# Values steps of two or three key tiles, with a merge table of their own, in a cross-attention and RWKV kernel

## The edit

A values step now takes two key tiles (four units) in the whole sequences and three key tiles (three units) in the halves. There are still six buffers, and every matmul and exp is the same. In the stream, a whole step's second pair of score units now stands behind the values step before it. The merge table is another one.

```diff
--- before.py
+++ after.py
@@ -41,7 +41,9 @@
 SET_BEFORE = (None, None, 0, 1, 1)
 REGION_BEFORE = (None, 0, 1, 2, 2)
 PE_V = (3, 4)
-WHOLE_PV = HALVED * QUADS * STAGES
+HALF_STAGES = STAGES // 2
+WHOLE_PV = HALVED * QUADS * HALF_STAGES
+WHOLE_UNITS = HALVED * QUADS * STAGES * 2
 WHOLE_OT = HALVED * QUADS
 ST_BANKS = 2
 UNIT_BANKS = 3
@@ -100,14 +102,30 @@
 
 def ot_of(p):
 
-    return p // STAGES if p < WHOLE_PV else WHOLE_OT + (p - WHOLE_PV) // (STAGES // 2)
+    return p // HALF_STAGES if p < WHOLE_PV else WHOLE_OT + (p - WHOLE_PV) // 2
+
+
+def exps_of(p):
+
+    return 2 if p < WHOLE_PV else HALF_STAGES
 
 
 def exp_units(p, i):
 
     if p < WHOLE_PV:
-        return [(2 * p + u, p % STAGES, (2 * u, 2 * u + 1)) for u in range(2)]
-    return [(2 * p + i, 2 * ((p - WHOLE_PV) % (STAGES // 2)) + i, range(4))]
+        return [(4 * p + 2 * i + u, 2 * (p % HALF_STAGES) + i, (2 * u, 2 * u + 1)) for u in range(2)]
+    n = HALF_STAGES * (p - WHOLE_PV) + i
+    return [(WHOLE_UNITS + n, n % STAGES, range(4))]
+
+
+def units_through(p):
+
+    return 4 * (p + 1) if p < WHOLE_PV else WHOLE_UNITS + HALF_STAGES * (p - WHOLE_PV + 1)
+
+
+def pv_of(n):
+
+    return n // 4 if n < WHOLE_UNITS else WHOLE_PV + (n - WHOLE_UNITS) // HALF_STAGES
 
 
 def quad_of(o):
@@ -149,14 +167,16 @@
 
 def exp_stream():
     out = []
-    for p in range(WHOLE_PV + QT * QUADS * STAGES // 2):
-        steps = 1 if p < WHOLE_PV else 2
-        out += [("exp", p, i) for i in range(steps)]
+    for p in range(WHOLE_PV + QT * QUADS * 2):
+        late = p < WHOLE_PV
+        out += [("exp", p, i) for i in range(exps_of(p) - late)]
         if p:
             out.append(("pv", p - 1))
         o = ot_of(p)
         if p and o != ot_of(p - 1) and o % 2 == 0:
             out.append(("unit", "oq", o // 2 - 1))
+        if late:
+            out.append(("exp", p, 1))
     return out + [("pv", p), ("unit", "oq", o // 2)]
 
 
@@ -164,19 +184,19 @@
     return [({"-": "post", "2": "pair"}.get(who, "unit"), n, b) for n, who in (TAIL_V if b in PE_V else TAIL)]
 
 
-ORDER = ("k5 q s q k q2 v m q m q m2 s m3 q m q m4 v m8 s2 m3 x m2 v m v m x m k2 m v m x2 m2 x2 m x2 m x m2 x2 m k3 x "
...
-         "43")
+ORDER = ("k5 q2 s k q2 s v q2 m5 q m2 q m5 v m7 s m3 k m2 k m x v x m2 v m k m k x2 m2 x m2 k x2 m x m2 s 0 x m x k x "
...
+         "3 42")
...
@@ -594,8 +614,8 @@
                             pe.wait_ge(v_ones, 1)
                     if first and o:
                         pe.wait_ge(oT_taken, o)
-                    pe.wait_ge(exp_done, 2 * p + 2)
-                    units = [u for i in range(1 if n_q == TQ else 2) for u in exp_units(p, i)]
+                    pe.wait_ge(exp_done, units_through(p))
+                    units = [u for i in range(exps_of(p)) for u in exp_units(p, i)]
                     for n, nt, heads in units:
                         moving = probs[n % UNITS_P][:].rearrange("p a n -> p (a n)")
                         for k, j in enumerate(heads):
@@ -832,7 +852,7 @@
                 if kind == "exp":
                     for n, _, _ in exp_units(*step[1:]):
                         if n >= UNITS_P:
-                            act.wait_ge(pv_done, (n - UNITS_P) // 2 + 1)
+                            act.wait_ge(pv_done, pv_of(n - UNITS_P) + 1)
                         act.wait_ge(st_ready, n + 1)
                         act_fn(probs[n % UNITS_P][:], pST[n % ST_BANKS][:], ACT.Exp, scale=1.0 / DH)\
                             .then_inc(exp_done, 1)
@@ -911,7 +931,7 @@
                         if b == 0 and i == 0:
                             act.wait_ge(v_ones, 1)
                         if b >= 2 and i == 0:
-                            act.wait_ge(pv_done, STAGES * QUADS * (b - 1))
+                            act.wait_ge(pv_done, HALF_STAGES * QUADS * (b - 1))
                         at = 2 * i * NH * VW
                         vn = Vn[b % 2][:, at:at + 2 * NH * VW].rearrange("p (a h d) -> p a h d", a=2, h=NH)
                         last = act_fn(vn[:, :, :, 0:DH],
```

## What the kernel has to compute

```python
q = (latents @ q_w + q_b).reshape(b, k_len, NH, DH)
kv = (h @ kv_w + kv_b).reshape(b, p + k_len, NH, DH, 2)
kmat, v = (kv[..., 0], kv[..., 1])
attn = jnp.einsum('bkhd,bnhd->bhkn', q, kmat) / DH
attn = jnp.where(full_mask[:, None, None, :], attn, -jnp.inf)
attn = jax.nn.softmax(attn.astype(jnp.float32), axis=-1).astype(q.dtype)
attn_out = jnp.einsum('bhkn,bnhd->bkhd', attn, v).reshape(b, k_len, H)
...
out = jax.nn.gelu(out @ mlp_w1 + mlp_b1) @ mlp_w2 + mlp_b2
return out + residual
```

## Baseline

| | |
|---|---|
| time, median of 2 runs | 474.25 us (474.14 to 474.35) |
| the profiled execution's own time | 474.91 us |
| span in its profile | 473.1 us |
| granted TensorE clock, mean | 0.975 of full speed |
| busy: PE, PEld | 429.4 us (91%), 282.8 us (60%) |
| busy: DVE, ACT, POOL | 341.9 us (72%), 228.5 us (48%), 108.9 us (23%) |
| exps (L837) | 192, 104.9 us busy |
| values matmuls (L603) | 960, from 54.6 to 390.1 us, 61.9 us busy |

### One profiled run, no edit

How to read it: one execution, slowest core, us unless ns; L and a number is a source line. 1 busy time by engine, 2 the same in 40 slices (tenths; PEclk the granted TensorE clock), 3 DMA queues, 4 the chain that set the end, 5 groups by cost and what they waited for, 6 DMA issues and landing times. The chain is left out here.

```text
span 473.1 us, 8472 instructions
## 1 busy us (share of the span) xinstructions
PE 429.4 (91%) x3168; PEld 282.8 (60%) x3168; DVE 341.9 (72%) x707; ACT 228.5 (48%) x465; POOL 108.9 (23%) x123
## 2 busy tenths in 40 slices
PE   4868999899999999999999989999999998889486
PEld 2533544355557644668566545787676877868364
DVE  3775656637565488689899799756867785988983
ACT  1511566566575473365553645453347863513132
POOL 8000011211100021133411421600126252132420
PEclk9995999999999999999999989999999999999898
DMA  4689945366482070910203700300171000000000
GB/s 167 199 244 320 360 137 137 89 197 205 141 204 61 0 224 23 210 38 1 68 2 97 173 0 3 112 1 0 50 153 46 1 3 0 2 1 1 1 12 33
DMA packets 24074, 43.96 MB, mean 93 GB/s; under 512 B 2283, under 2 KB 18575, under 8 KB 22882
## 3 DMA queue, kind: packets, MB, share of 16 engines
q1 hardware_dynamic: 21922, 37.44, 28.2%
q10 hardware_dynamic: 2112, 6.00, 3.5%
HBM read 28.84 MB, written 14.52 MB: 92 GB/s over the span
## 5 line engine op out<-in xcount | busy, mean ns | idle before, releaser
L1154 DVE TENSOR_REDUCE mx<-pMX 128x1 f32<-128x512 f32 (+1 forms) x192 | 125.1, 685 | 43.8 <-PE pMX L566 42.9
L837 ACT ACTIVATE probs<-pST 128x512 f32<-128x512 f32 x192 | 104.9, 596 | 63.7 <-PE pST L581 62.1
L566 PE MATMUL pMX<-Kst,Qst 97*128 97x512 bf16 (+1 forms) x256 | 71.6, 340 | 11.2 <-DVE mx L1154 5.8
L581 PE MATMUL pST<-Qst,Kst 99*128 99x256 bf16 (+1 forms) x480 | 63.5, 254 | 3.4 <-DMA Qst<-mT 1.5
L603 PE MATMUL pO<-probs,Vn 128*32 128x256 f32 (+1 forms) x960 | 61.9, 348 | 0.0
L581 PEld LDWEIGHTS pST<-Qst,Kst 99*128 99x128 bf16 x480 | 36.3, 98 | 34.3 <-ACT probs L837 16.3
L566 PEld LDWEIGHTS pMX<-Kst,Qst 97*128 97x128 bf16 x256 | 22.0, 98 | 45.6 <-DVE mx L1154 24.7
L1111 DVE TENSOR_TENSOR_SCAN A<-four,COL,A 128x256 f32<-128x256 f32 (+1 forms) x64 | 41.6, 711 | 0.2
L630 PE MATMUL pW<-hT,Wkq 128*128 128x256 f32 (+1 forms) x96 | 31.5, 474 | 6.1 <-DMA hT<-hT 6.1
L996 POOL TENSOR_TENSOR A<-A 128x1024 bf16<-128x1024 f32 x6 | 12.8, 2129 | 93.7 <-ACT A L866 93.7
L603 PEld LDWEIGHTS pO<-probs,Vn 128*32 128x32 f32 x960 | 20.6, 109 | 22.8 <-issue 18.4
(11 more groups left out here) (157 smaller groups left out, 650.0 us busy)
## 6 DMA issues: line engine op xcount, KB each, us to landing
Kst<-k_stack SPq DMA_DIRECT2D x15, 576.0 KB
A<-v_rows SPq DMA_DIRECT2D x6, 1024.0 KB, 9.7
k_stack<-A SPq DMA_DIRECT2D x8, 576.0 KB, 4.3
k_stack<-A SPq DMA_DIRECT2D x8, 384.0 KB, 2.7
Qst<-q_stack SPq DMA_DIRECT2D x15, 192.0 KB
hT<-hT SPq DMA_DIRECT2D x3, 768.0 KB, 8.1
Wsq<-w_sq ACTq DMA_DIRECT2D x1, 2048.0 KB, 17.9
q_stack<-A SPq DMA_DIRECT2D x8, 192.0 KB, 4.7
```

The lines of the kernel that those rows point to most:

```text
L566: last = mm(pMX[n % 2][:, at:at + hi - lo], Qst[s][0:R_MASK + 1, h, qt * P:(qt + 1) * P], Kst[s][0:R_MASK + 1, h, lo:hi], start=True, stop ...
L581: last = mm(into[:, k * n_q:(k + 1) * n_q], Kst[s][0:R_LO + 1, h, nt * P:(nt + 1) * P], Qst[s][0:R_LO + 1, h, t0:t0 + n_q], start=True, st ...
L837: act_fn(probs[n % UNITS_P][:], pST[n % ST_BANKS][:], ACT.Exp, scale=1.0 / DH)\
L1154: v.tensor_reduce(dst, src, AX.X, ALU.max).then_inc(max_done, 1)
```

## On the chip

Faster: a run takes 3.1% less time than it did.

| | before | after |
|---|---|---|
| time, median | 474.56 us (473.18 to 477.50, 10 runs) | 461.41 us (456.97 to 463.99, 11 runs) |
| ratio | 1 | 0.969 (95% interval 0.965 to 0.973) |
| the profiled execution's own time | 474.91 us | 464.35 us |
| span in its profile | 473.1 us | 462.6 us |

The change makes the kernel 13 us faster. Of the 11 executions of the changed kernel five took 457.0 to 459.3 us and six 461.4 to 464.0 us, and the profiled one is among its slowest, so that its span shows 10.5 of these 13 us. A second profile of the same kernel, of an execution of 457.2 us, stands beside it where the two differ.

A forecast was written before the change was run, and what follows sets the result against it. TensorE was taken as the bound in the stretch with the values steps; 10.1 us saved on 44 visits, less some loss, left 8 to 9 us net, so 465.5 us was predicted, range 455 to 476 us.

The forecast's parts named there:

- TensorE is the bound there: In the stretch with the values steps, TensorE is busy 91% of the span and ScalarE runs behind it.
- A visit costs 0.23 us beyond its streaming, 44 visits 10.1 us: Values matmuls on TensorE: 0.09 us to get in plus 0.14 us more per step; 44 fewer steps save 10.1 us.
- Some of it is lost, 8 to 9 us net: Some removed visits fall into remaining waits, and the start and last 80 us keep theirs; 8 to 9 us net.
- The new table is worth some microseconds either way: The new merge table changes the order of everything, worth some microseconds faster or slower; no sign given.
- The values step should seldom wait, since two exps can run ahead: Two key tiles need four of six exp buffers, so TensorE should seldom wait at a values step; no size given.
- the feared 31 us: TensorE's loss if all 52 values steps waited for one 0.596 us exp: about 495 us; slower by over 2%, chance 0.07.

The follow-up runs named there:

- their control: The kernel before, with ScalarE taking the exp of only half of a unit's columns and ones in the rest: 472.18 us, ratio 0.992.

## Looking back

### Why the prediction was right, and what it left out

The prediction gave 465.5 us with a range of 455 to 476 us; the kernel takes 461.4 us, 13.1 us less than the 474.6 us before (ratio 0.969, interval 0.965 to 0.973). Its range held, but it counted on 9 us of the 13, and gave the larger chance (0.49) to a change within 2%, which did not come.

The main cause is that TensorE goes into and out of the values matmuls less often. With the new merge table in both kernels, steps of one tile in the three whole sequences took 468.73 us and steps of two tiles 458.17 us on the same chip: 36 fewer visits, 10.6 us, of which 8.3 us can be read from the starts of the groups.

- *TensorE is the bound there.* Right. Its busy time fell by 10.9 us from 429.4 to 418.5 us, its idle time stayed at 44 us, and the span fell by 10.5 us in the same two profiles. In a second profile of the changed kernel busy time fell by 15.2 of the 17.7 us that the span fell.
- *A visit costs 0.23 us beyond its streaming, 44 visits 10.1 us.* Right. In the trace of the changed kernel a second tile in the same step costs 0.43 us where a step of its own held TensorE 0.57 us, and the 0.09 us to get in are paid once; summed over the 44 visits this is 10.1 us again. The 960 values matmuls went from 61.9 to 52.6 us of busy time.
- *Some of it is lost, 8 to 9 us net.* This term was mis-sized: no loss is seen in the new table. Two tiles in a step instead of one, in the same table, brought 10.6 us on one chip (9.7 us between the means of all executions), and not less than the 8.3 us of the 36 visits, and TensorE's idle time did not grow (42.0 to 41.2 us).
- *The new table is worth some microseconds either way.* The sum set this term to zero without a reason, and it was not zero. With the new table and steps of one tile in the whole sequences the kernel took 468.73 and 468.78 us in two sets of runs, beside 476.30 and 475.94 us: 7.6 and 7.2 us, of which the eight visits saved in the halves are some 1.9 us. In the profiles a wait of TensorE for VectorE near the end is cut from 5.9 to 1.8 us, but its idle time falls by only 1.7 us in all, and the other matmuls take 2.8 us less at a mean granted clock of 0.982 instead of 0.975. Whether the table causes the better clock, or how often it does, stays open.
- *The values step should seldom wait, since two exps can run ahead.* Right as it stands: TensorE has no idle time before the values matmuls, in the kernel before, the changed kernel, or the merged steps in the old table, and the feared 31 us did not come. But the danger was elsewhere. Merged steps in the old table took 480.7 us beside 476.3 us. A values step had stood between the scores of two tiles and gave ScalarE time for the exps that free the two score banks; without it TensorE waited 9.3 us before the scores where it had waited 0.8 us. In the changed kernel, with the new table, it waits 2.9 us there. With exps of half the columns that wait fell by 4.7 us, and the merged steps lost 0.2 us to their control and not 4.4. The prediction looked for this danger at the values step and overlooked the banks ahead of it. About 6 us of what that kernel lost have no explanation yet.

So the price of a visit was known, but that it could be won depended on the table: the same merging gave 10.6 us in one table and lost 4.4 us in the other, with 480.7 us, outside the predicted range. The prediction gave no reason why the new table should suit the larger steps, so that its sign and its range held is in part luck.

The steps and the table together, 10.6 and 7.6 us, are 18.1 us in the runs on one chip (476.30 to 458.17 us, ratio 0.960); in the first comparison it was 13.1 us. The executions of the changed kernel differ in how long TensorE stands at its low clock (last section): in the first comparison the median fell on one of 461.4 us, while three of the four later ones took less than 459 us.

### What to carry to other kernels

Here a small group of matmuls with another weight shape cost 0.23 us a visit beyond its streaming; read such a cost from the starts of the groups beside it, and count visits, not matmuls. Merging such groups also takes away the work that stood between the producers of their inputs: look at every two-bank hand-over around them, and redo the order, or the gain comes back as waiting. When a change brings a new order along, give the order a term of its own in the sum: here the same table was worth 6 us or so without the merged steps in the whole sequences, and the merged steps without the table lost 4.4 us.

### What the hardware showed that was not expected

One and the same kernel took 457 to 464 us, and its two profiles show a cause. The windows of 5 us of the profile with a span of 462.6 us, then of the one with 455.4 us (busy of PE, PEld, DVE, ACT, POOL, granted clock as a share of full speed, DMA share, GB/s):

```profile
75.00:80.00 5.00, 2.97 (x20) 2.21 (x17) 1.65 (x7) 2.89 (x6) 0.00 (x0) 1.00 0.97 256
80.00:85.00 5.00, 4.60 (x22) 1.82 (x23) 1.29 (x2) 0.00 (x0) 0.00 (x0) 0.66 1.01 248
```

```profile
75.00:80.00 5.00, 4.62 (x37) 2.81 (x35) 2.69 (x8) 2.89 (x6) 0.00 (x0) 1.00 1.01 261
80.00:85.00 5.00, 5.00 (x28) 3.14 (x30) 1.95 (x3) 2.51 (x6) 0.00 (x0) 1.00 0.79 195
```

In the first, TensorE waits 2.43 us for a transfer, in the second 0.38 us, at the same place of the program:

```profile
80.40 0.60 PE L586 MATMUL pMX<-Kst,Qst 97*128 97x512 bf16 x2 [2.43 <-DMA Qst<-q_stack]
80.93 1.60 PE L623 MATMUL pO<-probs,Vn 128*32 128x256 f32 x16
82.47 3.10 PE L650 MATMUL pW<-hT,Wkq 128*128 128x512 f32 x4
```

```profile
78.10 0.60 PE L586 MATMUL pMX<-Kst,Qst 97*128 97x512 bf16 x2 [0.38 <-DMA Qst<-q_stack]
78.63 1.07 PE L623 MATMUL pO<-probs,Vn 128*32 128x256 f32 x16
79.63 1.98 PE L650 MATMUL pW<-hT,Wkq 128*128 128x512 f32 x4
```

After the longer wait the engine is granted a mean of 0.66 in the next window, which is part of it at the lower of the two levels, 1.2 GHz; a values step of two tiles takes 1.60 us there and not 1.07, and four matmuls of 512 columns 3.10 and not 1.98. So with a wait that is 2.05 us longer go 0.54 + 1.11 us more in the two groups behind it, from start to start: 3.7 of the 7.2 us between the two spans. Most of the rest arises in the last 80 us. The Trainium skill, "TensorE: Matmul & The Clock Gate", section "What's actually happening", has these two levels, set by how busy the engine has been. The rows agree: TensorE was busy 2.97 of the 5 us before the fall, and 4.62 where the clock stayed at 1.00. The kernel with the new table and steps of one tile shows the same at this place: in its execution of 474.07 us a wait of 2.21 us and then a mean of 0.66, in that of 468.46 us no wait and 1.00. At the start the granted clocks differ too, for reasons that no run here separates: from 30 to 50 us they are 0.87, 0.50, 0.50 and 0.76 in the four windows of the kernel before, 1.00, 0.52, 0.80 and 1.00 with the new table and steps of one tile, and 0.66, 0.75, 0.90 and 1.00 in the second profile of the changed kernel.
